# Normalised input transposed by VectorE blocks and a DRAM round trip instead of TensorE transposes, in a fused scan and ternary-FFN kernel

**Trace summary.** How to read it: one execution, slowest core, us unless ns; L and a number is a source line. 1 busy time by engine, 2 the same in 40 slices (tenths; PEclk the granted TensorE clock), 3 DMA queues, 4 the chain that set the end, 5 groups by cost and what they waited for, 6 DMA issues and landing times.

```text
span 829.3 us, 15495 instructions
## 1 busy us (share of the span) xinstructions
PE 801.4 (97%) x4752; PEld 704.2 (85%) x4752; DVE 583.0 (70%) x1103; ACT 557.6 (67%) x937; POOL 231.7 (28%) x753
## 2 busy tenths in 40 slices
PE   2889999999999999999999999999999999999997
PEld 2678888888888888888888888888888888888886
DVE  4757867667777766776776678676677767667764
ACT  3557766676776676676667677667667766766763
POOL 4332133332223333212333222333322233332200
PEclk9989999999999999999999999999999999999999
DMA  8000111001111101111110111110011111011001
GB/s 270 2 0 1 52 51 51 28 25 52 52 51 51 51 12 38 51 51 51 51 45 6 51 51 51 51 51 26 25 51 51 51 51 51 10 42 52 26 26 52
DMA packets 37951, 37.42 MB, mean 45 GB/s; under 512 B 2705, under 2 KB 37281, under 8 KB 37921
## 3 DMA queue, kind: packets, MB, share of 16 engines
q1 hardware_dynamic: 36000, 36.51, 13.9%
q10 hardware_dynamic: 1920, 0.54, 0.4%
HBM read 20.27 MB, written 16.78 MB: 45 GB/s over the span
## 4 chain that ended last, share of the span: by engine, by line
PE 95%; issue 2%; DVE 2%; POOL 1%; ACT 0%; DMA 0%; DVEq 0%
PE bank L851 29%; PE bank L842 28%; PE bank L779 16%; PE bank L843 7%; PE bank L832 6%; PE bank L792 4%; PE bank L822 1%; PE bank L821 1%; PE bank L811 1%; PE bank L812 1%; PE bank L903 0%; PE bank L868 0%; DVE s_row_inv L732 0%; DVE sign L681 0%; DVE stats L561 0%
## 5 line engine op out<-in xcount | busy, mean ns | idle before, releaser
L456 ACT ACTIVATE r_buf<-bank,s 128x512 f32<-128x512 f32 x256 | 176.5, 689 | 215.0 <-PE bank L843 212.4
L851 PE MATMUL bank<-tern,q_h 128*128 128x256 f32 x1024 | 257.7, 284 | 0.7 <-DVE q_l L621 0.7
L851 PE MATMUL bank<-tern,q_l 128*128 128x256 f32 x1024 | 256.5, 283 | 0.0
L621 DVE TENSOR_TENSOR q_l<-q_buf,q_h 128x512 fp32r<-128x512 f32 x256 | 176.7, 690 | 106.0 <-ACT q_h L465 100.6
L842 PE MATMUL bank<-xT_l,tern 128*128 128x512 f32 x512 | 202.7, 396 | 0.0
L851 PEld LDWEIGHTS bank<-tern,q_l 128*128 128x128 f32 x1024 | 195.8, 191 | 7.9
L851 PEld LDWEIGHTS bank<-tern,q_h 128*128 128x128 f32 x1024 | 194.8, 190 | 9.0 <-DVE q_l L621 0.9
L842 PE MATMUL bank<-xT_h,tern 128*128 128x512 f32 x512 | 201.3, 393 | 0.4 <-ACT low_st L508 0.4
L382 POOL TENSOR_TENSOR fg_l<-fg,fg_h 128x512 fp32r<-128x512 f32 x32 | 54.8, 1713 | 477.5 <-ACT fg_h L433 477.5
L462 ACT ACTIVATE q_buf<-r_buf 128x512 f32<-128x512 f32 x256 | 161.5, 631 | 12.9
L619 DVE CAST q_h<-q_buf 128x512 fp32r<-128x512 f32 x128 | 54.4, 425 | 114.1 <-ACT q_buf L462 113.6
(11 more groups left out here) (137 smaller groups left out, 1174.2 us busy)
## 6 DMA issues: line engine op xcount, KB each, us to landing
xbuf<-L_attn_x SPq DMA_DIRECT2D x32, 512.0 KB, 4.6
out<-obuf SPq DMA_DIRECT2D x31, 512.0 KB, 3.2
wfc_nat<-L_ffn_w_fc SPq DMA_DIRECT2D x1, 1024.0 KB, 11.2
wpj_nat<-L_ffn_w_proj SPq DMA_DIRECT2D x1, 1024.0 KB, 8.2
wu_nat<-L_attn_W_U SPq DMA_DIRECT2D x1, 512.0 KB, 8.7
out<-obuf SPq DMA_DIRECT2D x2, 256.0 KB, 2.2
wv_all<-L_attn_W_V ACTq DMA_DIRECT2D x1, 256.0 KB, 6.3
wtop_nat<-L_attn_W_toP ACTq DMA_DIRECT2D x1, 128.0 KB, 6.8
```

The source lines that it names most:

```text
L456: act.activation(r_buf[:, h % 2, :], p_bank[h % 2][:, :], ACT.Relu, scale=s1[:, h:h + 1]).then_inc(r_done, 1)
L621: dve.tensor_tensor(q_l[:, h % QR, :], q_buf[:, h % QR, :], q_h[:, h % QR, :], ALU.subtract).then_inc(ql_done, 1)
L851: ins = pe.matmul(y_bank[c // 2][:, cols], m[:, h % QR, rows], tern2[:, h, :], start=False, stop=(h == H - 1 and c % 2 == 1 and m is q_l))
```

**Old kernel.**

- median of 3 runs (lowest to highest): 830.48 us (830.05 to 831.15)
- the profiled execution: its own time, its span: 831.09 us, 829.3 us
- TensorE matmul busy: 801.4 us, 97% of the span
- VectorE busy: 583.0 us, 70%
- ScalarE busy: 557.6 us, 67%
- GpSimd busy: 231.7 us, 28%
- mean granted TensorE clock: 0.995 of full speed
- DMA, mean over the span: 45 GB/s

**Reference program.**

```python
xn  = (x - mean(x)) / sqrt(var(x) + 1e-5)             # over the 256 channels
# branch 1: gated scan, P = 128, ALPHA = 4, PR = 64
t   = (einsum(xn, W_U) * W_V).sum(-1) + xn @ W_toP
lam = sigmoid(sigmoid(xn @ W_F) @ W_lam)
s   = scan(s * lam + t @ B_mat)                        # along the 1,024 tokens
y1  = (t + s @ C_mat) @ W_fromP
# branch 2: ternary weights, hidden 1024, low rank 16
h   = bitlinear(xn, w_fc) + gate * (xn @ v.T @ fast_b.T @ u.T)
y2  = bitlinear(relu(h) ** 2, w_proj)
out = x + y1 + y2
```

**Patch.**

- The transposes of tiles 2 to 31 leave TensorE; tiles 0 and 1 keep them.
- For those tiles VectorE transposes `xn` in blocks of 32x32 within SBUF (`turn_blocks`, one instruction over 128x1024 elements). The SyncE queue then writes the blocks in 4 transfers to a DRAM scratch and reads them back in one as `xT`. `xT_high` and `xT_low` read `xT` in SBUF instead of the PSUM banks.
- The normalisation moves ahead: `moments(i+3)` at chunk 7 of tile i, `guess(i+2)` at chunk 0, `norm(i+2)` and `turn_blocks(i+2)` at chunk 2.
- On VectorE `y_scaled(i-1)` stands ahead of the split of chunk 1 instead of that of chunk 2, and `add_residual(i-1)` ahead of that of chunk 3 instead of 5.
- An unused tile of 3,968 bytes per partition at the front of SBUF (`fill`) is gone, and 8,192 bytes for `x_blk` and `xT` are added behind `xn`.

```diff
-        sb("fill", [P, (HOT - FIRST) // 4])
+        x_across = nc.dram_tensor("x_across", [TURNS, D, TOK], F32, kind="Internal").ap()
...
+        x_blk = sb("x_blk", [P, D // BLK, CH, BLK])
+        xT = sb("xT", [P, KD, P // BLK, CH, BLK])
...
+            def turn_across(i, k):
+                groups = P // BLK
+                sp.wait_ge(blocks_done, at(i, 1, 1 - TURNS))
+                for a in range(groups):
+                    rows = slice(a * BLK, (a + 1) * BLK)
+                    sp.dma_start(x_across[k % TURNS].rearrange("(j r) m -> r j m", r=BLK)[:, :, a * P:(a + 1) * P],
+                                 x_blk[rows, :, :, :].rearrange("r j c t -> r j (c t)")).then_inc(across_out, 16)
+                sp.wait_ge(across_out, at(i, 16 * groups, 16 * groups * (1 - TURNS)))
+                sp.dma_start(xT[:, :, :, :, :].rearrange("p k a c t -> p k (a c t)"),
+                             x_across[k % TURNS].rearrange("(k p) m -> p k m", p=P)).then_inc(across_back, 16)
+
             def tile_steps(i, k):
+                if not (isinstance(i, int) and i + 2 >= NT):
+                    turn_across(i + 2, k + 2)
...
+            moments_of(2)
             def tile_steps(i, k):
                 if not is_tile(i, NT - 1):
                     fg_low(i + 1)
-                if not (isinstance(i, int) and i + 2 >= NT):
-                    moments_of(i + 2)
+                if not (isinstance(i, int) and i + 3 >= NT):
+                    moments_of(i + 3)
...
+                        act.wait_ge(across_back, at(i, 16, 16 * (1 - TURNS)))
+                        act.activation(xT_h[:, k % 2, half, :].rearrange("p (c a t) -> p c a t", c=CH, t=BLK),
+                                       xT[:, half, :, :, :].rearrange("p a c t -> p c a t"),
+                                       ACT.Copy).then_inc(xTh_done, 1)
...
+            def turn_blocks(i):
+                dve.wait_ge(xn_done, at(i, CH, CH))
+                dve.wait_ge(across_out, at(i, 16 * P // BLK, -16 * P // BLK * TURNS))
+                dve.transpose(x_blk[:, :, :, :].rearrange("p j c t -> p c j t"),
+                              xn[:, :, :].rearrange("p c (j f) -> p c j f", f=BLK)).then_inc(blocks_done, 1)
...
+                else:
+                    t_low(i)
+                    split_q(i, 0)
+                if two_more:
+                    guess(i + 2)
...
+                if not last:
+                    xT_low(i + 1, k + 1)
+                if not first:
+                    y_scaled(i - 1)
+                split_q(i, 1)
+                if two_more:
+                    norm(i + 2, k + 2, range(CH))
+                    turn_blocks(i + 2)
+                split_q(i, 2)
+                if not first:
+                    add_residual(i - 1, k - 1)
+                split_q(i, 3)
...
+                split_q(i, 6)
+                if three_more:
+                    moments(i + 3, k + 3)
+                split_q(i, 7)
...
             def uz_product(i, k):
                 pe.wait_ge(xTl_done, at(i, KD, KD))
+                pe.wait_ge(scan_done, at(i, 1, 0))
+                pe.wait_ge(zl_done, at(i, 1, 0))
...
-                        if h == 0:
-                            turn_x(i + 1)
+                        if h == 0 and first:
+                            turn_x(1)
```

More of the change, by code:

```diff
@@ L38 @@
 TOK = 512
-FIRST = 16512
-HOT = 20480
+BLK = 32
+TURNS = 2
 CH = TOK // P
@@ L219, in build @@
         xT_ready = sem("xT_ready")
+        blocks_done = sem("blocks_done")
+        across_out = sem("across_out")
+        across_back = sem("across_back")
         xTh_done = sem("xTh_done")
@@ L423, in xT_high @@
                 for half in range(KD):
-                    act.wait_ge(xT_ready, at(i, KD, half + 1))
                     act.wait_ge(p_ready, at(i, H, -H))
-                    act.activation(xT_h[:, k % 2, half, :], m_bank[half][:, :], ACT.Copy).then_inc(xTh_done, 1)
+                    if isinstance(i, int) and i < TURNS:
+                        act.wait_ge(xT_ready, at(i, KD, half + 1))
+                        act.activation(xT_h[:, k % 2, half, :], m_bank[half][:, :], ACT.Copy).then_inc(xTh_done, 1)
+                    else:
[3 more added lines that the diff above has]
+                                       ACT.Copy).then_inc(xTh_done, 1)
             def gates(i):
@@ L570, in norm @@
                 dve.wait_ge(rstd_done, at(i, 1, 1))
-                dve.wait_ge(xT_ready, at(i, KD, 0))
+                if isinstance(i, int) and i <= TURNS:
+                    dve.wait_ge(xT_ready, at(i, KD, 0))
+                else:
+                    dve.wait_ge(blocks_done, at(i, 1, -TURNS))
                 for c in chunks:
@@ L578, in xT_low @@
                     dve.wait_ge(xTh_done, at(i, KD, half + 1))
-                    dve.tensor_tensor(xT_l[:, k % 2, half, :], m_bank[half][:, :], xT_h[:, k % 2, half, :],
-                                      ALU.subtract).then_inc(xTl_done, 1)
+                    if isinstance(i, int) and i < TURNS:
+                        dve.tensor_tensor(xT_l[:, k % 2, half, :], m_bank[half][:, :], xT_h[:, k % 2, half, :],
+                                          ALU.subtract).then_inc(xTl_done, 1)
+                    else:
+                        dve.tensor_tensor(xT_l[:, k % 2, half, :].rearrange("p (c a t) -> p c a t", c=CH, t=BLK),
+                                          xT[:, half, :, :, :].rearrange("p a c t -> p c a t"),
+                                          xT_h[:, k % 2, half, :].rearrange("p (c a t) -> p c a t", c=CH, t=BLK),
+                                          ALU.subtract).then_inc(xTl_done, 1)
             def z_low(i, k):
@@ L725, in tile_steps @@
             def tile_steps(i, k):
-                last = is_tile(i, NT - 1)
+                first, last = is_tile(i, 0), is_tile(i, NT - 1)
                 two_more = not (isinstance(i, int) and i + 2 >= NT)
[L728 to L740, removed]
-                    if h == 0:
[L742 to L765, removed]
@@ new lines, in tile_steps @@
+                three_more = not (isinstance(i, int) and i + 3 >= NT)
+                if first:
+                    b = written(S2_STEP)
+                    link(dve.tensor_copy(s2_row[:, :], b[:, 0:D]))
+                    dve.reciprocal(s2_row_inv[:, :], b[:, 0:D]).then_inc(prep_vec, 1)
+                    wait_read(dve, S2_STEP)
+                    dve.wait_ge(w_loaded["from"], 16)
+                    dve.tensor_tensor(wfrom_over[:, :], wfrom_nat[:, :], s2_row_inv[:, :], ALU.mult
+                                      ).then_inc(wfrom_over_done, 1)
+                    split_q(0, 0)
+                    norm(1, 1, range(CH))
+                    t_low(0)
+                    moments(2, 2)
+                else:
+                    t_low(i)
+                    split_q(i, 0)
@@ new lines, in tile_steps @@
+                if two_more:
+                    guess(i + 2)
+                if first:
+                    dve.wait_ge(wfrom_h_done, 1)
+                    dve.tensor_tensor(wfrom_l[:, :], wfrom_over[:, :], wfrom_h[:, :],
+                                      ALU.subtract).then_inc(wfrom_split, 1)
+                if not last:
[6 more added lines that the diff above has]
+                    turn_blocks(i + 2)
@@ new lines, in tile_steps @@
+                split_q(i, 2)
+                if not first:
+                    add_residual(i - 1, k - 1)
+                split_q(i, 3)
+                if not last:
+                    z_low(i + 1, k + 1)
+                split_q(i, 4)
+                if not last:
+                    decay_sum(i + 1)
+                split_q(i, 5)
+                if not last:
+                    scan(i + 1, k + 1)
+                split_q(i, 6)
+                if three_more:
+                    moments(i + 3, k + 3)
```

**Effect.** Run time went down by 1.3%.

The changed kernel takes 819.97 us (819.24 to 820.07, 4 runs), the kernel before 830.67 us (830.05 to 831.15) beside it. The ratio is 0.987, 95% interval 0.9853 to 0.9887: 10.7 us faster, where 23.5 us were forecast and the forecast range ended at 814.

What follows compares the result with a forecast made beforehand. TensorE was taken as the bound; 26 us saved over 30 tiles, less 1 to 3 us at the start and 0 to 4 us for shifted operands, gave 807 us, range 803 to 814.

Steps and rivals of the forecast that it cites:

- Bound: Whole kernel: TensorE sets the time, the chain of waits on it for 95% of the span; a tile takes about 25 us.
- Transposes off TensorE: TensorE stream, 30 tiles: eight transposes leave, giving up 0.79 us plus 0.08 us of slow first matmul per tile, 26 us.
- They have over half a tile: Transfers of the transpose: a write and a read behind each other take 10 to 12 us, with over half a tile available.
- the other terms of the sum: Forecast time: 26 us gained in 30 tiles, less 1 to 3 us at the start and 0 to 4 us for shifted operands.
- Slack: VectorE: idle some 7 us per tile covers the block transpose and a norm waiting one or two microseconds for GpSimd.
- Block transpose: VectorE: the added block transpose, which no row prices, estimated at once or twice four normalising instructions, 1.4 to 2.8 us.
- The way to a slower end: Split of chunk 2: block transpose over 6 us makes TensorE wait; at 1.2 us per tile, 840 us; slower overall 0.06.
- DMA share about 0.3: Transfers: DMA share rises from 0.13 to perhaps 0.3.
- Start, 1 to 3 us: Kernel start: statistics, moments and normalisation of tile 2 stand close together on VectorE, costing 1 to 3 us.
- Operands shifted in SBUF: All operands in SBUF, filler gone: the shift may change the distance of matmuls; unpriced, 0 to 4 us allowed.

**Why the prediction was too fast by 13 us.**

The direction was right; the size was forecast twice too large. By steps:

- **Bound.** I took TensorE as the bound: 97% busy, the chain on it for 95%. Right for the kernel before, not for the changed one.
- **Transposes off TensorE, 0.87 us per tile, 26 us in all.** Right in size. The traces give 25.4 us over 30 tiles once the new gaps ahead of the gate product, the first product that reads the transposed input, are taken out (13.0 us in all), and with the load of x ahead of the transfers the period fell from 24.38 to 23.56 us.
- **"They have over half a tile", of the transfers.** This step failed: it put the wait that the transfers cause at nothing, and it was 12.8 us. I priced the write and read-back against the one consumer they feed, the split of `xT` in the next tile, and there they are indeed early. I did not follow what stands behind them in the SyncE list. The next load of x is issued only after the four writes have landed and the read-back and the old output's store are issued. In the same change its statistics moved forward to chunk 7. In the kernel before a load was issued 12.2 us ahead of its statistics, in the changed one 5.6, and it took 5.5 us to land. The statistics lead to the moments, the first guess of 1/sqrt, the Newton steps and the norm that start the next transfers. That closes a loop around VectorE, SyncE's transfers and GpSimd. It took 23.8 us in the round shown and 24.0 on average, where TensorE needs 23.5 once the loop is open. Putting the statistics back alone was not tried, so the parts of the two moves are not told apart.
- **Main cause, shown.** The place of the load of x behind the transfers cost the changed kernel 12 to 13 us. Moving the load ahead of them, with the old output's store that precedes it and nothing else, brought it from 820.0 to 807.2 us. The gaps at the gate product fell from 13.0 to 1.7 us, the statistics' waits for a load from 25 to 1, and TensorE's share of the chain rose from 12% to 94%. The time is then the 807 us that I had forecast: the other terms of the sum held, and this wait is what it lacked. On VectorE the first guess of the next normalisation stands ahead of the low part of `xT`, which the gate product needs. Putting the guess behind it instead took the gaps away as well (1.5 us left) and left the kernel at 820.2 us: the wait only moved to other products. With both edits it took 803.7 us.
- **Slack.** I took VectorE's idle time (some 7 us per tile) as cover for a `norm` that waits one or two microseconds for GpSimd. The wait came, 1.20 us in each tile, and with the load moved ahead it stood there unchanged, 37.4 us in all in both kernels, while TensorE's gaps went. So that cover held. What I did not ask is whether the same idle time covers a latency in a loop that passes through VectorE: it does not, and the changed kernel shows VectorE 80% busy while the loop sets the pace.
- **Block transpose, 1.4 to 2.8 us estimated.** It took 1.245 us each time. The way to a slower end that I named, over 6 us, was far off.
- **DMA share about 0.3.** 0.30 to 0.32 in the middle stretches. Right, and not the limit.
- **Start, 1 to 3 us.** 2.75 us at the first gate product of tile 1. Right: the guess of tile 2 waits 2.19 us for GpSimd ahead of the low part of `xT` of tile 1, and TensorE idles 3.3 us there. The granted clock is 0.66 from 56 to 60 us, behind that idling, and matmuls stand 0.43 us apart there at first instead of 0.23.
- **Operands shifted in SBUF, 0 to 4 us allowed.** Nothing: the kernel before without the unused tile at the front of SBUF took 830.9 us against 830.0, with an interval of the ratio that holds 1.

**What to carry to other kernels.**

When a transfer joins a queue, list what is issued behind it there, and follow that to the next time this queue is released. If the path returns to the transfer within one iteration, add up the loop's latencies, without the waits in it, and compare them with the period of the bounding engine; idle time on the engines passed says nothing of it. A small wait at each joint is the sign of such a loop. The shares of the chain are a weak one: here they were 12% on TensorE in the kernel that the loop held, and 20% in the fastest, which it did not. The test is to take one edge out of the loop, since mending only the place where the bound engine waits moves the wait elsewhere. Here the load of x needed nothing from the transfers of the transpose, and belonged ahead of them.

**What was unexpected of the hardware.**

- **Norm takes longer beside GpSimd's subtraction.** The four instructions of `norm` took 1.38 us together in the kernel before and 2.32 to 2.43 in the changed one. Three keep 0.40 us each; one takes up to 1.39 us while GpSimd's subtraction for the low part of the gate (`fg_l`, 1.29 us) runs. That subtraction itself was 1.77 us at the median before and 1.29 after. GpSimd's 128x4 operations, 0.20 us each for the most part, take 0.5 to 0.7 us when they fall on some VectorE instructions; the last of the moments at 438.51 us in the changed kernel's trace took 0.68, beside a VectorE subtraction that began at 438.45. The Trainium skill, "SBUF — State Buffer", Terms, says that VectorE and GpSimd share a port pair by an exclusive lock, held for a full instruction. The single long `norm` instruction agrees; that the lock is what made it wait was not tried.
- **Small transfers do not land in proportion to their bytes.** In the changed kernel a write of 128 KB landed in 2.5 us at the median and the read of 512 KB in 4.0. SyncE needed 1.85 us to issue the four writes. With the load of x issued just ahead of them it needed 2.8 us on average, and a write landed in 3.9.
